# Shift rows of two softmax attentions: sixteen broadcast products per pass against four padded products, a copy and four row tiles

## Chip, cores and metric

The kernel runs on one core of one Trainium2 chip. Its time is the device time in microseconds (us), median of several executions. TensorE does the matrix products, VectorE (DVE) and ScalarE (ACT) the elementwise work and the reductions, GpSimd (POOL) slower elementwise work, SyncE (SP) issues most DMAs.

## What is computed

A decoder of two layers on x, 16 sequences of 128 tokens with 128 features. The change lies in the first layer's two softmax attentions: self-attention with projections, then attention on a context without input projections. Both have 16 heads of width 8:

```
q, k, v = x @ Wq, x @ Wk, x @ Wv           # self; the second takes ln(x), ctx, ctx
s = einsum('nqhd,nkhd->nqkh', q, k) / sqrt(8)
z = einsum('nqkh,nkhd->nqhd', softmax(s over k), v) @ Wout
```

After them come a butterfly feed-forward block, a gated linear attention, an autocorrelation attention and a mixture of experts, which the change does not touch.

## The kernel before, in words

`attention` (from L144) runs both attentions as one loop of 32 passes (V = 32), a pass being one sequence of one attention: passes 0 to 15 are self-attention, 16 to 31 the context. The 16 heads stand as 4 groups (G) of 4 heads (J); group g lives on partitions 32g to 32g+31 of q and of the masked keys `k_j` (POOL's `mask_keys`, L282) or `k_ctx`. Groups 0 and 1 are pair 0, groups 2 and 3 pair 1. [...]

A pass s has these steps on TensorE:

- `scores(s, pair)` (L569): for each group of the pair a bf16 product of 32 rows and 512 columns into `bank_s`, of which there are only two, so pair 1 waits until pair 0 has been reduced. DVE's `maximum(s, g)` (L473) reduces each to the negated row maximum of four heads, in `nmax`.
- `maxima` (L582): 16 bf16 products of 128 columns, one per head, which spread a column of `nmax` over a 128x128 block of the group's `bank_t` through the identity. Group g's four wait for the exponentials of the pass before, which read that bank, and for their own maximum.
- `shifted_scores` (L588): 16 f32 products of 32 rows and 128 columns, added to those banks, heads outside and groups inside. An f32 product is two matmul records (512 calls, 1,024 records).
- `values` (L608, L612): ACT's four exponentials (L413) of the pass before go into 16 f32 products with 32 output columns each, and the quotient of two passes before is transposed into the same bank, which releases ACT's `copy_mix` (L419).
- `mix` (L620, L624): transposes and the output product. DVE then divides (L479, L481) and adds to x (L490), and takes statistics of an earlier pass (L495).
- in 15 of the passes `fill` (L545 transposes, L550 and L553 projections) makes the next group's normalised rows, k, q or v in `bank_r`, which ACT's `copy_round` copies; ACT's `normalise` (L385) stands behind it. Self passes 0, 4, 8 hold k, 1, 5, 9 hold q, 2, 6, 10 hold v, and 3 and 7 transposes; 13, 17, 21, 25 hold transposes for q of the context.

The order of TensorE's loop body i (from L639) is:

```
shifted_scores(i); values(i); scores(i+1, 1); maxima(i+1, (0, 1))
mix(i); fill(...); maxima(i+1, (2, 3)); scores(i+2, 0)
```

ACT's body is exponentials of groups 0 and 1, `copy_mix`, exponentials 2 and 3, `copy_round`, `normalise`. Before the loop ACT also makes eight decay masks for the linear attention (L439), which need the exponential table. DVE's body is the four maxima of pass i+1 with `stats` between, `divide(i-1)`, `finish(i-2)`.

Of the kernel before, what the change touches and what calls it, by code (L numbers as in the profile page):

```python
# [14 lines left out]
BF16 = mybir.dt.bfloat16  # L15
# [7 lines left out]
T = 128  # L23
D = 128
EPS = 1e-5
G, J = 4, 4
# [80 lines left out]
class AttnMem:  # L107


    def __init__(self, core, part):  # L110
        def sb(name, shape, dt=FP32):
            return part.enter_context(core.nc.sbuf_tensor(name, shape, dt))

        self.n = sb("at_n", [T, 2, Q, D])
        self.nT = sb("at_nT", [D, Q * T])
        self.q = sb("at_q", [D, 2, Q, T])
        self.kT = sb("at_kT", [D, 2, Q, T])
        self.k_j = sb("at_k_j", [D, K_SLOTS, J, T])
        self.k_ctx = sb("at_k_ctx", [D, B, J, T])
        self.v = sb("at_v", [T, 2, Q, G * J, 32])  # L120
        self.nmax = sb("at_nmax", [T, G * J], BF16)
        self.p = sb("at_p", [T, 2, G * J, T])
        self.mix = sb("at_mix", [128, 3, T])
        self.rden = sb("at_rden", [T, G * J])
        self.o = sb("at_o", [T, G * J, DH])
        self.mask = sb("at_mask", [D, J])
        self.neg_mean = sb("at_neg_mean", [T, B])
        self.shift = sb("at_shift", [T, B])
        self.w_out = [sb(f"at_w_out{i}", [D, D]) for i in range(2)]
        self.wq, self.wk, self.wv = (sb(f"at_{w}", [D, D]) for w in ("wq", "wk", "wv"))  # L130
        self.ctx = sb("at_ctx", [T, B, D])
        self.bias = sb("at_bias", [T, D])


Q = 4
K_SLOTS = 3
GROUPS = B // Q
V = 2 * B
LO, HI = 5, 4
# [9 lines left out]
def attention(core, m, f, lin, a):  # L149
# [14 lines left out]
    nc = core.nc  # L164
    (x_in0, x_in1, x_in2, x_in3, ident_in, proj_in, mask_in, out_in, decay_in, lin_in, ctx_in, k_ctx_in, up_in,
     down_in, bias_in, small_in, made, zeroed, stat, varied, rstd, next_var, next_rstd, decay_ready, raised, normed, x_res,
     k_made, v_made, filled, copied, scored, maxed, shifted, exped, pv_done, mix_copied, mixed, rden_done, o_done,
     x_done, folded, bias_folded, bias_out, bias_back) = core.sems(
        "at",
        "x_in0 x_in1 x_in2 x_in3 ident_in proj_in mask_in out_in decay_in lin_in ctx_in k_ctx_in up_in "  # L170
        "down_in bias_in small_in made zeroed stat varied rstd next_var next_rstd decay_ready raised normed x_res "
        "k_made v_made filled copied scored maxed shifted exped pv_done mix_copied mixed rden_done o_done "
        "x_done folded bias_folded bias_out bias_back")
    x_in = (x_in0, x_in1, x_in2, x_in3)
    stage_in = core.sems("at", " ".join(f"stage_in{i}" for i in range(STAGES)))
# [37 lines left out]
    with nc.Block() as block:  # L213
# [51 lines left out]
        def _(pool):  # L265
# [66 lines left out]
            pool.memset(core.ones[:, :], 1.0).then_inc(made, 1)  # L332
            pool.wait_ge(ident_in, 16)
            pool.tensor_copy(core.ident_b[:, :], core.ident[:, :]).then_inc(made, 1)
            pool.wait_ge(made, 4)
            inverse(0)
            inverse(1)
# [4 lines left out]
            mask_keys(1)  # L342
            residual(1)
            mask_keys(2)
            inverse(3)
            step = 0
            for i in range(V):
# [30 lines left out]
        def _(act):  # L378
# [37 lines left out]
            def copy_mix(i):  # L416
# [3 lines left out]
                               bank_o[:, 0:3 * T].rearrange("p (h t) -> p h t", t=T)[:, cols, :], ACT.Copy)\  # L420
                    .then_inc(mix_copied, 1)

            act.dma_start(lin.decay[:, :], a["L1_attn_decay_log"].partition_broadcast(T)).then_inc(decay_in, 16)
            act.wait_ge(decay_ready, 1)
            act.activation(lin.decay[:, :], lin.decay[:, :], ACT.Exp, scale=-1.0).then_inc(raised, 1)
# [6 lines left out]
            for s in range(Q, 2 * Q):  # L432
                normalise(s)
            copy_round(Q)
            normalise(2 * Q)
            act.wait_ge(decay_ready, 3)
            act.wait_ge(lin_in, 48)
# [3 lines left out]
            for i in range(V + 2):  # L441
                for g in range(G):
                    if i < V:
                        exps(i, g)
                    if g == 1 and i >= 1:
                        copy_mix(i)
                if i in round_at:
                    copy_round(round_at[i])
                for s in norm_at.get(i, ()):
                    normalise(s)  # L450
# [3 lines left out]
        def _(dve):  # L454
# [15 lines left out]

            def maximum(s, g):
                dve.wait_ge(scored, G * s + g + 1)
                dve.tensor_reduce(m.nmax[:, J * g:J * g + J], bank_s[g % 2][:, :].rearrange("p (j t) -> p j t", j=J),  # L473
                                  AX.X, ALU.max, negate=True).then_inc(maxed, 1)

            def divide(s):
# [34 lines left out]
            dve.tensor_scalar(lin.decay[:, :], lin.decay[:, :], -1.0, None, ALU.mult).then_inc(decay_ready, 1)  # L511
            dve.wait_ge(lin_in, 48)
            dve.tensor_scalar(lin.gate_bias[:, :], lin.gate_bias[:, :], 0.5, None, ALU.mult).then_inc(decay_ready, 1)
            for g in range(G):
                maximum(0, g)
            for i in range(V + 2):
                for g in range(G):
                    if i + 1 < V:
                        maximum(i + 1, g)
                    if g == 1 and 0 <= i - 3:  # L520
                        stats(i - 3)
                if 0 <= i - 1 < V:
                    divide(i - 1)
                if i >= 2:
                    finish(i - 2)
                if var_at(i) is not None:
# [9 lines left out]
        def _(pe):  # L536
# [33 lines left out]
                              bf16_head(keys(s, g).rearrange("p j t -> p (j t)")), start=True, stop=True)\  # L570
                        .then_inc(scored, 1)

            def maxima(s, groups):
                if s >= V:
                    return
                for g in groups:
                    if s:
                        pe.wait_ge(exped, G * (s - 1) + g + 1)
                    pe.wait_ge(maxed, G * s + g + 1)
                    for j in range(J):  # L580
                        h = J * g + j
                        pe.matmul(bank_t[g][:, j * T:(j + 1) * T], m.nmax[:, h:h + 1].to_broadcast([T, T]),  # L582
                                  core.ident_b[:, :], start=(j == 0), stop=False, skip_group_check=True)

            def shifted_scores(s):
                for j in range(J):
                    for g in range(G):
                        mm = pe.matmul(bank_t[g][:, j * T:(j + 1) * T], keys(s, g)[:, j, :], queries(s, g),  # L588
                                       start=False, stop=(j == J - 1), skip_group_check=True)
                        if j == J - 1:  # L590
                            mm.then_inc(shifted, 1)

            def values(i):
                if i >= 2:
# [38 lines left out]
            scores(0, 0)  # L633
            fill(Q)
            scores(0, 1)
            pe.wait_ge(copied, Q)
            pe.wait_ge(made, 4)
            maxima(0, range(G))
            scores(1, 0)  # L639
            for i in range(V + 2):  # L640
                if i < V:
                    shifted_scores(i)
                if i >= 1:
                    values(i)
                scores(i + 1, 1)
                maxima(i + 1, (0, 1))
                if i >= 1:
                    mix(i)
                if i in round_at:
                    fill(round_at[i])  # L650
                maxima(i + 1, (2, 3))
                scores(i + 2, 0)


def value_slots(v):
# [1515 lines left out]
```

## Time and profile before

| | us |
|---|---|
| median of 3 runs | 579.97 (579.59 to 581.71) |
| profiled execution | 579.76 |
| its span in the profile | 578.0 |
| passes 0 to 31, first exponential of each | 24.57 to 172.47 |
| TensorE busy in the span | 470.6 (81%) |
| DVE / ACT / POOL busy in the span | 342.1 / 246.8 / 207.0 |
| TensorE's mean granted clock | 0.881 |

The profile's times count from the start of the span; 1.8 us of the execution lie outside it. [...] A line `PE ... x32 1.27` in the timeline is a merged run of 32 records that lasts 1.27 us from the first start to the last end. [...]

### The profile page before, as it was taken

What the parts mean: (1) busy time and instruction counts of PE and PEld (TensorE: products, weight loads), DVE (VectorE), ACT (ScalarE), POOL (GpSimd) and SP (SyncE); (2) the same over time, 40 slices, a digit from 0 to 9 for tenths busy, and PEclk for the clock granted to TensorE, in tenths of its full rate; (3) what the DMA queues carried; (4) which work ended last, traced back from release to release, by engine and by line L of the source; (5) the groups of instructions that cost most, each with busy time, mean ns of one, the idle gap of its engine ahead of it and who ended that gap; (6) DMA issues with size and microseconds to landing.
All of it is one profiled execution on the core that took longest, in us unless ns stands there. A gap on an engine that the chain in (4) does not pass through costs nothing. (4 is left out here: it accounts for less than half of the span.)

```text
span 578.0 us, 13410 instructions
## 1 busy us (share of the span) xinstructions
PE 470.6 (81%) x5196; PEld 376.8 (65%) x5196; DVE 342.1 (59%) x938; ACT 246.8 (43%) x530; POOL 207.0 (36%) x230
## 2 busy tenths in 40 slices
PE   2899999999994997999999997999266443499960
PEld 1587777777773676899889996878255432367640
DVE  5566777777763342666666665363777577745113
ACT  4777676666552434555455551322022200145430
POOL 3557767799403322300000001121643100557740
PEclk9899999999997897999999997898667555589995
DMA  7980322200000002000000000400003400124516
GB/s 221 384 313 32 109 78 75 76 3 2 4 2 1 0 0 84 2 0 0 0 0 0 0 0 2 105 18 1 0 1 135 162 2 0 30 74 121 146 35 222
DMA packets 26793, 35.25 MB, mean 61 GB/s; under 512 B 5292, under 2 KB 18808, under 8 KB 26488
## 3 DMA queue, kind: packets, MB, share of 16 engines
q1 hardware_dynamic: 23720, 30.28, 16.3%
q0 software_dynamic: 1280, 2.71, 1.7%
q10 hardware_dynamic: 1744, 1.58, 0.8%
q8 instruction: 35, 0.57, 0.4%
q14 instruction: 14, 0.11, 0.1%
HBM read 28.97 MB, written 5.58 MB: 60 GB/s over the span
## 5 line engine op out<-in xcount | busy, mean ns | idle before, releaser
L473 DVE TENSOR_REDUCE at_nmax<-bank 128x4 bf16<-128x512 f32 x128 | 82.4, 685 | 43.8 <-PE bank L569 43.8
L413 ACT ACTIVATE at_p<-bank 128x512 f32<-128x512 f32 x128 | 69.3, 596 | 38.1 <-PE bank L588 38.1
L95 POOL TENSOR_TENSOR var<-var,eps 128x12 f32<-128x12 f32 (+1 forms) x8 | 1.7, 210 | 176.3 <-DVE var L88 176.3
L582 PE MATMUL bank<-ident_b,at_nmax 128*128 128x128 bf16 x512 | 42.6, 221 | 4.4 <-DVE at_nmax L473 3.7
L582 PEld LDWEIGHTS bank<-ident_b,at_nmax 128*128 128x128 bf16 x512 | 30.7, 98 | 18.9 <-issue 9.3
L1687 POOL DMA_INDIRECT mo_rows<-mo_table,mo_src_row x20 | 23.2, 1159 | 44.0 <-DVE mo_dst_row L2023 39.2
L608 PE MATMUL bank<-at_p,at_v 128*32 128x128 f32 x1024 | 34.6, 276 | 0.9 <-DVE x L490 0.9
L1855 PE MATMUL bank<-mo_w,mo_h 128*128 128x128 f32 (+1 forms) x192 | 33.8, 298 | 0.3
L1855 PEld LDWEIGHTS bank<-mo_w,mo_h 128*128 128x128 f32 (+1 forms) x192 | 23.8, 175 | 12.2 <-issue 7.5
L1081 PE MATMUL bank<-li_v,li_am 128*128 128x65 f32 x256 | 30.4, 272 | 0.5 <-issue 0.5
L1081 PEld LDWEIGHTS bank<-li_v,li_am 128*128 128x128 f32 x256 | 29.9, 192 | 0.7 <-issue 0.7
L608 PEld LDWEIGHTS bank<-at_p,at_v 128*32 128x32 f32 x1024 | 26.0, 109 | 4.8 <-DVE at_o L481 1.1
L2032 DVE SCALAR_TENSOR_TENSOR mo_y<-bank,mo_rows,mo_gb 128x128 f32<-128x128 f32 (+1 forms) x24 | 7.3, 346 | 32.7 <-PE bank L1855 32.5
L1756 ACT ACTIVATE mo_h<-bank,mo_b 128x308 f32<-128x308 f32 (+1 forms) x32 | 16.7, 522 | 22.5 <-PE bank L1847 22.4
L1796 PE MATMUL bank<-mo_reached,mo_ones_b 128*128 128x56 bf16 x160 | 11.1, 228 | 18.7 <-DVE mo_reached L1946 18.4
L282 POOL TENSOR_TENSOR at_k_j<-at_kT,at_mask 128x512 f32<-128x512 f32 x16 | 16.6, 1039 | 26.0 <-PE bank L588 23.0
L921 DVE TENSOR_TENSOR li_am<-bank,li_mask 128x512 f32<-128x512 f32 x32 | 20.6, 686 | 8.8 <-PE bank L1069 8.6
L1696 POOL DMA_INDIRECT mo_planes<-mo_y,mo_dst_row x20 | 19.6, 979 | 15.7 <-DVE mo_y L2032 11.2
L1739 ACT ACTIVATE mo_xT<-bank 128x384 f32<-128x384 f32 (+1 forms) x8 | 3.5, 437 | 50.6 <-PE bank L1837 50.6
L1847 PE MATMUL bank<-mo_xT,mo_w 128*128 128x308 f32 (+1 forms) x64 | 23.9, 479 | 0.6 <-ACT mo_xT L1739 0.6
L1372 ACT ACTIVATE au_zq<-bank 128x256 f32<-128x256 f32 x16 | 6.1, 383 | 39.1 <-PE bank L1416 39.1
L1047 PEld LDWEIGHTS bank<-li_nT,li_wg 128*128 128x128 f32 x128 | 17.0, 193 | 8.2 <-issue 8.2
(279 smaller groups left out, 1224.7 us busy)
## 6 DMA issues: line engine op xcount, KB each, us to landing
fo_w<-in_up_stages SPq DMA_DIRECT2D x9, 512.0 KB, 9.4
fo_w<-in_down_stages SPq DMA_DIRECT2D x9, 512.0 KB, 4.4
at_k_ctx<-in_ctx_heads SPq DMA_DIRECT2D x1, 4096.0 KB, 21.8
mo_w<-in_L_ffn_W SPq DMA_DIRECT2D x16, 256.0 KB, 3.2
mo_planes<-mo_zeros SPq DMA_DIRECT2D x1, 2048.0 KB, 7.5
mo_table<-mo_n SPq DMA_DIRECT2D x1, 1088.0 KB, 4.0
x<-in_x SPq DMA_DIRECT2D x4, 256.0 KB, 3.5
au_ctx<-in_ctx SPq DMA_DIRECT2D x4, 256.0 KB, 3.4
```

Source lines behind the costliest of these rows:

```text
L413: act.activation(m.p[:, s % 2, J * g:J * g + J, :], bank_t[g][:, :].rearrange("p (j t) -> p j t", j=J), ACT.Exp, scale=scale).then_inc(exp ...
L473: dve.tensor_reduce(m.nmax[:, J * g:J * g + J], bank_s[g % 2][:, :].rearrange("p (j t) -> p j t", j=J), AX.X, ALU.max, negate=True).then_i ...
L582: pe.matmul(bank_t[g][:, j * T:(j + 1) * T], m.nmax[:, h:h + 1].to_broadcast([T, T]), core.ident_b[:, :], start=(j == 0), stop=False, skip ...
L608: mm = pe.matmul(bank_o[32 * c:32 * c + 32, half * T:half * T + T], m.v[:, g % 2, s % Q, h, :], m.p[:, s % 2, h, :], start=(odd == 0), sto ...
L921: dve.tensor_tensor(am[:, half * i:half * i + half, :], bank_a[i][:, :].rearrange("p (h t) -> p h t", h=half), m.mask[:, half * i:half * i ...
L1047: mm = pe.matmul(bank[:, c * T:(c + 1) * T], w[:, c * 128:(c + 1) * 128], nT[:, :], start=True, stop=True)
L1081: mm = pe.matmul(bank_num[h // half][:, i * V1:(i + 1) * V1], am[:, slot(h), :], v[:, h, :], start=True, stop=True)
L1687: pool.indirect_dma_start(out=rows[:, pair, tile, :], out_offset=None, in_=table, in_offset=bass.IndirectOffsetOnAxis(ap=src_row[:, pair, ...
L1696: pool.indirect_dma_start(out=planes, out_offset=bass.IndirectOffsetOnAxis(ap=dst_row[:, pair, tile:tile + 1], axis=0), in_=y[:, pair, til ...
L1756: act.activation(h[:, c, 0:width(e)], bank_up[c % 2][:, 0:width(e)], ACT.Silu, bias=b1[:, e, c:c + 1]).then_inc(silu_done, 1)
L1847: pe.matmul(bank_up[c % 2][:, 0:width(e)], w1[:, e % 2, c * 128:(c + 1) * 128], xT[:, e // 2 % 2, columns(e)], start=True, stop=True).then ...
L1855: mm = pe.matmul(y_bank(tile)[at, 0:D], h[:, c, cols], w2[:, e % 2, c, :], start=(c == 0), stop=(c == CH6 - 1))
```

## The change

`nmax` becomes a zero-padded tile [T, J, 128]: the maximum of head j of group g goes to column 32g of slice j (DVE writes four elements 129 apart). Per pass, `rows_of_maxima` turns it by four bf16 products of 128 columns into `bank_r` (row 32g then holds group g's maxima over queries, four heads side by side); a new ACT copy `copy_rows` brings the 128x512 bank to SBUF as bf16; `maxima` becomes one bf16 product per group, 32 rows and 512 columns, ones times that row tile. The maxima of pair 0 are computed one pass earlier, and the scores that feed them. `shifted_scores` takes pair 0 whole, then pair 1. `copy_mix` moves behind the third exponential, with `copy_rows` behind it. The rows share `bank_r` with `fill`, so each waits for the other's copy. The key slots go from 3 to 4, which adds one `mask_keys` before the loop, and POOL gets two memsets.

```diff
-        self.nmax = sb("at_nmax", [T, G * J], BF16)
+        self.nmax = sb("at_nmax", [T, J, 128], BF16)
+        self.nmax_rows = sb("at_nmax_rows", [128, J * T], BF16)
+        self.ones_b = sb("at_ones_b", [128, 128], BF16)
-K_SLOTS = 3
+K_SLOTS = 4
...
+            pool.memset(m.nmax[:, :, :], 0.0).then_inc(padded, 1)
+            pool.memset(m.ones_b[:, :], 1.0).then_inc(padded, 1)
...
             mask_keys(2)
+            mask_keys(3)
...
+            def copy_rows(s):
+                act.wait_ge(rows_made, s + 1)
+                act.activation(m.nmax_rows[:, :], bank_r[:, :], ACT.Copy).then_inc(rows_copied, 1)
...
             copy_round(Q)
+            copy_rows(0)
             normalise(2 * Q)
...
                 for g in range(G):
                     if i < V:
                         exps(i, g)
-                    if g == 1 and i >= 1:
+                    if g == 2 and i >= 1:
                         copy_mix(i)
+                    if g == 2 and i + 1 < V:
+                        copy_rows(i + 1)
...
+                rows_of = slice(32 * g, 32 * g + (J - 1) * 129 + 1, 129)
...
             for g in range(G):
                 maximum(0, g)
+            for g in range(2):
+                maximum(1, g)
             for i in range(V + 2):
-                for g in range(G):
+                for g in range(2, G):
                     if i + 1 < V:
                         maximum(i + 1, g)
-                    if g == 1 and 0 <= i - 3:
-                        stats(i - 3)
+                if 0 <= i - 3:
+                    stats(i - 3)
+                for g in range(2):
+                    if i + 2 < V:
+                        maximum(i + 2, g)
...
+            def rows_of_maxima(s, rounds_so_far):
+                if s >= V:
+                    return
+                pe.wait_ge(maxed, G * (s + 1))
+                pe.wait_ge(copied, rounds_so_far)
+                for j in range(J):
+                    mm = pe.matmul(bank_r[:, j * T:(j + 1) * T], m.nmax[:, j, :], core.ident_b[:, :],
+                                   start=True, stop=True)
+                mm.then_inc(rows_made, 1)
+
+            def maxima(s):
+                if s >= V:
+                    return
+                pe.wait_ge(rows_copied, s + 1)
+                for g in range(G):
                     if s:
                         pe.wait_ge(exped, G * (s - 1) + g + 1)
-                    pe.wait_ge(maxed, G * s + g + 1)
+                    pe.matmul(bank_t[g][:, :], m.ones_b[rows(g), :], m.nmax_rows[rows(g), :],
+                              start=True, stop=False, skip_group_check=True)
+
+            def shifted_scores(s):
+                for pair in range(2):
                     for j in range(J):
-                        h = J * g + j
-                        pe.matmul(bank_t[g][:, j * T:(j + 1) * T], m.nmax[:, h:h + 1].to_broadcast([T, T]),
-                                  core.ident_b[:, :], start=(j == 0), stop=False, skip_group_check=True)
-
-            def shifted_scores(s):
-                for j in range(J):
-                    for g in range(G):
+                        for g in (2 * pair, 2 * pair + 1):
...
             scores(0, 1)
-            pe.wait_ge(copied, Q)
             pe.wait_ge(made, 4)
-            maxima(0, range(G))
+            pe.wait_ge(padded, 2)
+            rows_of_maxima(0, Q + 1)
             scores(1, 0)
+            maxima(0)
+            scores(1, 1)
+            done_rounds = Q + 1
             for i in range(V + 2):
                 if i < V:
                     shifted_scores(i)
                 if i >= 1:
                     values(i)
-                scores(i + 1, 1)
-                maxima(i + 1, (0, 1))
+                rows_of_maxima(i + 1, done_rounds)
+                scores(i + 2, 0)
                 if i >= 1:
                     mix(i)
                 if i in round_at:
+                    pe.wait_ge(rows_copied, i + 2)
                     fill(round_at[i])
-                maxima(i + 1, (2, 3))
-                scores(i + 2, 0)
+                    done_rounds = round_at[i] + 1
+                maxima(i + 1)
+                scores(i + 2, 1)
```

## Rows read from the trace of the kernel before

**Rows 1.** Windows cut at passes' first exponentials (us; busy by engine, records; PEclk, DMA, GB/s)

```profile
78.97:172.47 93.50, 90.07 (x1798) 71.63 (x1801) 69.60 (x178) 58.75 (x118) 62.18 (x55) 1.00 0.10 30
...
83.64:88.32 4.68, 4.47 (x93) 3.51 (x97) 3.43 (x9) 2.93 (x7) 4.36 (x5) 1.00 0.03 9
...
48.53:53.66 5.13, 5.13 (x95) 3.78 (x99) 3.43 (x9) 3.53 (x7) 2.53 (x4) 1.00 0.01 3
...
24.57:28.69 4.12, 3.41 (x56) 2.45 (x60) 2.17 (x4) 2.99 (x8) 1.04 (x1) 1.00 1.15 366
28.69:33.34 4.65, 4.65 (x88) 3.50 (x87) 3.03 (x7) 3.38 (x8) 1.04 (x1) 1.00 0.98 419
33.34:38.69 5.35, 5.35 (x102) 4.47 (x105) 3.22 (x8) 3.53 (x7) 3.36 (x2) 1.00 0.85 306
```

**Rows 2.** Timeline of one plain pass, i = 17 (start us, us, engine, line)

```profile
101.05 0.40 PE L569 MATMUL bank<-at_k_ctx,at_q 32*128 32x512 bf16 x2
...
101.07 1.27 PE L588 MATMUL bank<-at_q,at_k_ctx 32*128 32x128 f32 x32
...
102.27 1.08 PE L608 MATMUL bank<-at_p,at_v 128*32 128x128 f32 x32
102.38 1.08 ACT L413 ACTIVATE at_p<-bank 128x512 f32<-128x512 f32 x2 [1.56 <-PE bank L588]
...
103.29 0.33 PE L612 MATMUL bank<-ident,at_o 128*128 128x128 f32 x1
...
103.55 0.40 PE L569 MATMUL bank<-at_k_ctx,at_q 32*128 32x512 bf16 x2
103.65 0.49 ACT L419 ACTIVATE at_mix<-bank 128x384 f32<-128x384 f32 x1 [0.19 <-PE bank L612]
...
103.98 1.29 DVE L473 TENSOR_REDUCE at_nmax<-bank 128x4 bf16<-128x512 f32 x2 [1.00 <-PE bank L569]
104.04 1.09 ACT L413 ACTIVATE at_p<-bank 128x512 f32<-128x512 f32 x2
...
104.56 0.39 PE L624 MATMUL bank<-at_w_out,at_mix 128*128 128x128 f32 x2
...
105.41 0.38 PE L582 MATMUL bank<-ident_b,at_nmax 128*128 128x128 bf16 x4 [0.21 <-DVE at_nmax L473]
...
105.73 0.40 PE L569 MATMUL bank<-at_k_ctx,at_q 32*128 32x512 bf16 x2
```

**Rows 3.** Timeline of TensorE in the linear attention: two row groups, then full rows

```profile
230.19 1.16 PE L1069 MATMUL bank<-li_phi_q,li_phi_k 64*128 64x128 f32 x16
231.28 1.16 PE L1047 MATMUL bank<-li_nT,li_wk 128*128 128x128 f32 x8
```

**Rows 4.** Timeline of TensorE at the end of pass 5, which holds a fill

```profile
51.80 0.61 PE L582 MATMUL bank<-ident_b,at_nmax 128*128 128x128 bf16 x8
...
52.34 0.40 PE L569 MATMUL bank<-at_k_j,at_q 32*128 32x512 bf16 x2
```

**Rows 5.** Timeline before the loop, and of the first pass

```profile
0.82 0.20 POOL L332 MEMSET ones<- 128x128 f32 x1
...
6.20 0.20 POOL L269 TENSOR_TENSOR var<-var,eps 128x4 f32<-128x4 f32 x1 [1.27 <-DVE var L468]
...
19.93 0.60 ACT L393 ACTIVATE at_nT<-bank 128x512 f32<-128x512 f32 x1 [0.81 <-PE bank L545]
...
20.25 1.29 DVE L473 TENSOR_REDUCE at_nmax<-bank 128x4 bf16<-128x512 f32 x2 [1.46 <-PE bank L569]
20.42 0.48 ACT L385 ACTIVATE at_n<-x,at_shift,rstd 128x128 f32<-128x128 f32 x1
...
22.21 2.44 ACT L439 ACTIVATE li_mask<-li_gap,li_decay 128x128 f32<-128x128 f32 x8
```

**Rows 6.** Windows around the fall of the clock before the loop (columns as in rows 1)

```profile
17.33:20.73 3.40, 1.61 (x16) 0.97 (x14) 1.76 (x3) 2.59 (x7) 2.11 (x3) 1.00 1.03 417
...
20.74:24.15 3.41, 3.18 (x45) 2.70 (x44) 2.09 (x4) 3.38 (x9) 2.10 (x4) 0.50 1.04 369
```

More of the change, by code:

```diff
@@ L166, in attention @@
      down_in, bias_in, small_in, made, zeroed, stat, varied, rstd, next_var, next_rstd, decay_ready, raised, normed, x_res,
-     k_made, v_made, filled, copied, scored, maxed, shifted, exped, pv_done, mix_copied, mixed, rden_done, o_done,
+     padded, rows_made, rows_copied, k_made, v_made, filled, copied, scored, maxed, shifted, exped, pv_done, mix_copied, mixed, rden_done, o_done,
      x_done, folded, bias_folded, bias_out, bias_back) = core.sems(
@@ L171, in attention @@
         "down_in bias_in small_in made zeroed stat varied rstd next_var next_rstd decay_ready raised normed x_res "
-        "k_made v_made filled copied scored maxed shifted exped pv_done mix_copied mixed rden_done o_done "
+        "padded rows_made rows_copied k_made v_made filled copied scored maxed shifted exped pv_done mix_copied mixed rden_done o_done "
         "x_done folded bias_folded bias_out bias_back")
@@ L472, in maximum @@
                 dve.wait_ge(scored, G * s + g + 1)
-                dve.tensor_reduce(m.nmax[:, J * g:J * g + J], bank_s[g % 2][:, :].rearrange("p (j t) -> p j t", j=J),
+                rows_of = slice(32 * g, 32 * g + (J - 1) * 129 + 1, 129)
+                dve.tensor_reduce(m.nmax[:, :, :].rearrange("t j r -> t (j r)")[:, rows_of], bank_s[g % 2][:, :].rearrange("p (j t) -> p j t", j=J),
                                   AX.X, ALU.max, negate=True).then_inc(maxed, 1)
@@ L513, in _ @@
             dve.tensor_scalar(lin.gate_bias[:, :], lin.gate_bias[:, :], 0.5, None, ALU.mult).then_inc(decay_ready, 1)
+            dve.wait_ge(padded, 1)
             for g in range(G):
                 maximum(0, g)
+            for g in range(2):
+                maximum(1, g)
             for i in range(V + 2):
-                for g in range(G):
+                for g in range(2, G):
                     if i + 1 < V:
                         maximum(i + 1, g)
-                    if g == 1 and 0 <= i - 3:
-                        stats(i - 3)
+                if 0 <= i - 3:
[3 more added lines that the diff above has]
+                        maximum(i + 2, g)
                 if 0 <= i - 1 < V:
@@ L571, in scores @@
                         .then_inc(scored, 1)
-            def maxima(s, groups):
+            def rows_of_maxima(s, rounds_so_far):
                 if s >= V:
                     return
-                for g in groups:
+                pe.wait_ge(maxed, G * (s + 1))
[9 more added lines that the diff above has]
+                for g in range(G):
                     if s:
                         pe.wait_ge(exped, G * (s - 1) + g + 1)
-                    pe.wait_ge(maxed, G * s + g + 1)
+                    pe.matmul(bank_t[g][:, :], m.ones_b[rows(g), :], m.nmax_rows[rows(g), :],
+                              start=True, stop=False, skip_group_check=True)
+            def shifted_scores(s):
+                for pair in range(2):
                     for j in range(J):
-                        h = J * g + j
-                        pe.matmul(bank_t[g][:, j * T:(j + 1) * T], m.nmax[:, h:h + 1].to_broadcast([T, T]),
-                                  core.ident_b[:, :], start=(j == 0), stop=False, skip_group_check=True)
-            def shifted_scores(s):
-                for j in range(J):
-                    for g in range(G):
[L588 to L591, printed above, removed]
+                        for g in (2 * pair, 2 * pair + 1):
+                            mm = pe.matmul(bank_t[g][:, j * T:(j + 1) * T], keys(s, g)[:, j, :], queries(s, g),
+                                           start=False, stop=(j == J - 1), skip_group_check=True)
+                            if j == J - 1:
+                                mm.then_inc(shifted, 1)
             def values(i):
```

## The prediction

> **What bounds the kernel now.** I began with windows cut at the first exponential of passes. Passes 11 to 30 last 93.50 us, 4.675 each; a plain pass takes 4.68, one with a k, q or v fill 5.13 [rows 1]. TensorE shows 90.07 us busy there, DVE 69.60, ACT 58.75. [...] Let T = 101.05 be the start of the scores that stand just ahead of L588. Then:
>
> - L588 follows at once, L608 at T+1.22, L612 at T+2.24, the scores of the next pair (L569) at T+2.50;
> - DVE begins its two reductions 0.43 later and ends them at T+4.22;
> - the last four L582 products were waiting for just that (the releaser in the row is DVE, not ACT, whose fourth exponential ended at 105.13) and start at T+4.36;
> - 0.32 later come the next scores, at T+4.68, and with them the next T.
>
> So the loop is TensorE up to L569, then DVE 1.73 us with TensorE partly idle behind it, then four L582. ACT has room.
>
> **What goes.** Sixteen L582 products. Only the last four are on the loop: in the same order, scores follow them 0.32 later [rows 2]. The other twelve lie in the time in which DVE reduces, and cost nothing in a plain pass (at 0.06 each, 0.7, were TensorE the limit there: eight take 0.61 [rows 4], four 0.38). In a fill pass all eight of the second pair stand behind the fill and cost 0.54 (51.80 to 52.34) [rows 4].
>
> **What comes, plain pass.** Step by step from T:
>
> 1. The scores ahead of L588 are now those of groups 2 and 3, and L588 begins with groups 0 and 1. The pair whose rows the scores occupy starts late by their 512 columns, four times 0.06, less the weight load of the others. That was pair 0, now it is pair 1. The last record ends where it ended, and L608 again starts at T+1.22.
> 2. The order pair by pair. The price between its bounds is the largest unknown. 32 records of L588 take 1.27 [rows 2]; eight full-row records of the same length take 1.16, sixteen on two row groups also 1.16 [rows 3]. [...]
> 3. After L612 four bf16 products of 128 columns, at L582's 0.06, then the scores of pair 0: the scores move from T+2.50 to T+2.72. Their waits (all maxima of pass i+1, the last copy of `bank_r`) are over: DVE starts those maxima at T+0.5 and ends at T+1.8.
> 4. DVE's two reductions: +0.43, +1.30, so T+4.45. Four elements written 129 apart instead of side by side: 0 (the reduction reads 512 and writes 4). `divide` and `finish` (0.28 each after a 0.25 reciprocal) come behind and end about 0.5 after the next T, so the next maxima start 0.1 later than they could, which the 0.4 us of slack in step 3 takes.
> 5. The scores of pair 1 wait for DVE alone. L582 started 0.14 after DVE's end; a bare wait before the loop took 0.05. So next T at 4.50 to 4.56, I take 4.52. L588 stands behind this wait.
> 6. ACT: exponentials at T+1.22, 1.71, 2.19, `copy_mix` at T+2.67 (its data at T+2.60), done 3.17; `copy_rows` at T+3.06, 0.60 as the 512-column copy [rows 5], done 3.66; fourth exponential T+3.55 to 4.15. TensorE's `mix` is released at T+3.2 and its last L624 starts at T+3.61, as now (104.67). The row tiles of groups 0 to 2 run then, group 3's at T+4.2, on its own rows, 0.21. All end before 4.52. So ACT has 0.3 of slack.
>
> That is 4.68 to 4.52, -0.155, for the 20 passes 11 to 30 and the self passes 3 and 7; the transposes that six of them hold (four records, 0.46) lie in the wait for DVE, which ends at 4.45 where they end at 4.2: 22 x -0.155 = **-3.4**.
>
> **Fill passes 4, 5, 6, 8, 9, 10.** The fill ends at T+4.59 now (51.80 less 47.21) and then too, since L624 stands still. Behind it came eight L582 and the change of shape, 0.54. Now a change of shape, 0.09, and one 512-column row tile per group, side by side, 0.22: 4.90 for 5.13. 6 x -0.23 = **-1.4**. The fill's wait for `copy_rows` (T+3.66) is over when `mix` is (T+3.72).
>
> **Before the loop.** DVE's maxima of pass 0 end at 21.54. Then four products at the low clock (0.11 each) to 22.2, `copy_rows` to 22.85. ACT stands in that wait, and behind it are `normalise(8)`, the table load and the eight masks: they start at 22.75 and not at 20.42 [rows 5], so the first exponential moves from 24.57 to 26.9, **+2.3**. The scores of pass 1, pair 1, wait for DVE until 24.1, and L588 behind them ends before that. POOL's memsets (0.20 for 128x128, so up to 1.0 together) lie in its wait for DVE until 6.20 (else up to 1.0 more before the loop); the fourth `mask_keys` in its wait for pass 0 (else 1.04). POOL's later keys wait for the k copy of their own pass, about 4 us later, but are needed two passes on; it is busy 62.18 of 93.50. Passes 0 to 2 take 4.12, 4.65 and 5.35 now [rows 1]; I get 4.53, 4.85 and 4.90, since the fill of pass 0 waits for `copy_rows` behind three exponentials: **+0.15**.
>
> [...]
>
> **End.** `copy_mix` moves behind one exponential more, 0.07 after its data: **+0.1**. DMAs: none added or moved.
>
> Sum: -3.4 -1.4 +2.3 +0.15 +0.5 +0.1 = -1.75, from 579.76 to 578.0. The profiled execution is 0.2 under the median, so 578.2 for the median, -0.3%.
>
> **Rivals.**
>
> - *Pair 1 does not start beside pair 0.* Place: L588. L608 starts up to 0.8 later, everything to the next T with it, in 31 passes: +24.8, so 603; if group 2 waits for half of pair 0, 591. It decides from 0.15 us, little more than one step, since above that a plain pass is longer than 4.68. For it: the trace shows overtaking only between groups that alternate every second record; a short queue per row group would do that and fail here. Against: the span shown, 13 places and the weight loads between them, is near what is needed. [...] Chance 0.20.
> - *A shorter handover.* The new T waits for one semaphore and no exponential: 0.05 instead of the 0.07 more that I put in, in 28 passes, -1.6, and no extra clock stretch, -0.5: 576.1 (-0.66%). For it: the bare waits before the loop. Against: nothing near it in the loop. Chance 0.14.
> - *ACT closes the loop.* If `copy_rows` takes over 0.3 more than a 512-column copy, or the third exponential waits for pair 1, each further 0.1 is 3 us; with 0.2, 584. Against: 0.60 in three lines that copy such a bank. Chance 0.04.
>
> **How the numbers follow.** Forecast 0.62. 0.5% is 2.9 us, about what a measurement here can tell from no change. Around -1.8 with 0.03 a pass of doubt (1 us) and 1 to 2 us at the start, the forecast gives faster 0.20, same 0.41, slower 0.01. The second rival adds 0.14 faster, the first 0.18 slower and 0.02 same, the third 0.03 slower and 0.01 same: 0.34, 0.44, 0.22. The forecast's own range is 575 to 581. The range 573.5 to 590 leaves out the upper half of the first rival (0.10) and some 0.06 below.
>
> **What would show it.** Right: L588 32 records in 1.3 to 1.4, L608 1.2 after the scores, first exponentials 4.5 apart, DVE at TensorE's side as the releaser of the scores, the first at 26.9. Wrong: L588 near 2 us; ACT as releaser of the row tiles with TensorE idle; POOL as releaser of scores; PEclk 0.50 inside the loop.

## The result, and the profile after

| us | before | after |
|---|---|---|
| median on one chip | 579.78 (577.08 to 581.71) | 594.9 (591.79 to 596.64) |
| profiled execution | 579.76 | 591.79 |
| its span | 578.0 | 590.0 |
| first exponential of pass 0 / 3 / 11 / 31 | 24.57 / 38.69 / 78.97 / 172.47 | 27.06 / 44.08 / 85.46 / 183.80 |
| feed-forward block begins | 182.62 | 194.53 |

The ratio of the medians is 1.0263, with a 95% interval of 1.0209 to 1.0316: slower, by 15 us. The profiled execution of the kernel after is the fastest of its four, so the traces show 12.0 of the 15 us. They all arise before the feed-forward block, and the first exponentials date them: +2.5 before the loop, +2.9 in passes 0 to 2, +1.1 in passes 3 to 10, +4.8 in passes 11 to 30, +0.6 behind the last exponential.

The windows of the kernel after, with the columns of [rows 1]: 19 passes (11 to 29), one plain pass, passes 0 to 2, and two windows around the fall of the clock. PEclk is the share of TensorE's full clock that was granted: at 1.00 the L582 products of [rows 2] start 0.055 apart, at 0.50 those of pass 0 in the kernel before (21.08 to 21.30) start 0.107 apart. A plain pass takes 4.94 where it took 4.68. TensorE's records cover nearly all of it, 4.91, as before, where they cover 90.07 of 93.50 [rows 1]. They overlap, each L582 recorded as 0.22 long with the next one starting 0.055 behind it, so that this share alone names no bound.

```profile
85.46:179.25 93.79, 93.29 (x1559) 67.27 (x1557) 65.02 (x166) 65.47 (x133) 60.99 (x53) 1.00 0.10 30
110.14:115.08 4.94, 4.91 (x85) 3.48 (x83) 3.34 (x10) 3.42 (x8) 4.64 (x4) 1.00 0.33 111
...
27.06:33.48 6.42, 5.79 (x44) 3.27 (x44) 2.57 (x4) 3.48 (x9) 1.04 (x1) 0.50 1.00 424
33.48:38.80 5.32, 5.32 (x84) 3.62 (x84) 2.42 (x7) 3.94 (x8) 1.04 (x1) 0.93 0.69 274
38.80:44.08 5.28, 5.25 (x93) 4.35 (x93) 3.25 (x9) 4.03 (x9) 3.35 (x2) 1.00 0.66 226
17.15:20.56 3.41, 1.19 (x8) 0.52 (x6) 1.61 (x3) 2.55 (x6) 2.09 (x3) 1.00 1.02 413
20.56:34.22 13.66, 11.02 (x90) 7.29 (x90) 6.16 (x10) 8.83 (x20) 4.30 (x6) 0.50 1.00 370
```

The timeline of one plain pass, to be laid beside [rows 2]. Here T = 108.94; L588 is now the scores, L598 the padded products, L609 the row tiles, L616 the shifted scores, L636 and L640 the values, L430 the new copy:

```profile
108.94 0.40 PE L588 MATMUL bank<-at_k_ctx,at_q 32*128 32x512 bf16 x2
...
108.94 1.72 PE L616 MATMUL bank<-at_q,at_k_ctx 32*128 32x128 f32 x32
...
110.14 1.58 ACT L418 ACTIVATE at_p<-bank 128x512 f32<-128x512 f32 x3 [1.26 <-PE bank L616]
...
110.60 1.08 PE L636 MATMUL bank<-at_p,at_v 128*32 128x128 f32 x32
...
111.61 0.33 PE L640 MATMUL bank<-ident,at_o 128*128 128x128 f32 x1
...
111.77 0.39 PE L598 MATMUL bank<-ident_b,at_nmax 128*128 128x128 bf16 x4
111.97 0.49 ACT L424 ACTIVATE at_mix<-bank 128x384 f32<-128x384 f32 x1 [0.26 <-PE bank L640]
...
112.09 0.40 PE L588 MATMUL bank<-at_k_ctx,at_q 32*128 32x512 bf16 x2
112.36 0.59 ACT L430 ACTIVATE at_nmax_rows<-bank 128x512 bf16<-128x512 f32 x1
...
112.53 1.29 DVE L486 TENSOR_REDUCE at_nmax<-bank 128x4 bf16<-128x512 f32 x2 [1.56 <-PE bank L588]
...
113.11 0.77 PE L609 MATMUL bank<-at_nmax_rows,at_ones_b 32*128 32x512 bf16 x4
...
113.87 0.10 PEld L588 LDWEIGHTS bank<-at_k_ctx,at_q 32*128 32x128 bf16 x2 [0.29 <-DVE at_nmax L486]
```

One row is off: the 32 shifted scores take 1.72 and not 1.27, so the values start at T+1.66 where L608 started at T+1.22. Everything behind keeps the distances of the forecast: scores of pair 0 at T+3.15, DVE 0.44 later, its end at 113.82, the scores of pair 1 0.05 behind it. That is the forecast's pass plus 0.43.

In the raw times of the single records of this pass, groups 0 and 1 start their first records at 108.945 and 108.952, the second 0.21 later, and from there one every 0.11. The first weights of group 2 come at 109.504, right behind the fifth records of groups 0 and 1 (109.493 and 109.500). So the stream stood still until then. At that moment each of those groups had one record running and three waiting, and all 16 records of pair 0 had been passed on. This gave the theory that the experiments test (a row group being the 32 rows of the array on which one group's products run): **a row group takes one running record and three waiting ones; a fourth waiting record stops the whole stream, other row groups' records included.**

### The profile page after: what moved, and what is told of

It reads as the page before. It is cut to its first block and busy times, and to the rows that moved or that the text cites. A ratio compares the mean times of both kernels' runs of the same rounds, so it can differ in the third digit from the quotient of the medians.

```text
span 590.0 us, 12880 instructions
## 1 busy us (share of the span) xinstructions
PE 481.4 (82%) x4940; PEld 375.3 (64%) x4940; DVE 340.5 (58%) x938; ACT 262.6 (45%) x562; POOL 207.4 (35%) x232
## 3 DMA queue, kind: packets, MB, share of 16 engines
q0 software_dynamic: 1280, 2.71, 1.6%
## 5 line engine op out<-in xcount | busy, mean ns | idle before, releaser
L636 PE MATMUL bank<-at_p,at_v 128*32 128x128 f32 x1024 | 34.6, 276 | 0.9 <-DVE x L503 0.9
L616 PE MATMUL bank<-at_q,at_k_j 32*128 32x128 f32 x512 | 29.2, 298 | 0.0
L636 PEld LDWEIGHTS bank<-at_p,at_v 128*32 128x32 f32 x1024 | 26.0, 109 | 4.9 <-DVE at_o L494 1.1
L616 PEld LDWEIGHTS bank<-at_q,at_k_j 32*128 32x128 f32 x512 | 27.8, 203 | 0.3
L616 PE MATMUL bank<-at_q,at_k_ctx 32*128 32x128 f32 x512 | 27.5, 283 | 0.0
L1829 PE MATMUL bank<-mo_reached,mo_ones_b 128*128 128x56 bf16 x160 | 11.1, 228 | 18.7 <-DVE mo_reached L1979 18.6
L616 PEld LDWEIGHTS bank<-at_q,at_k_ctx 32*128 32x128 f32 x512 | 24.5, 186 | 0.0
```

The lines of the kernel that those rows point to most:

```text
L636: mm = pe.matmul(bank_o[32 * c:32 * c + 32, half * T:half * T + T], m.v[:, g % 2, s % Q, h, :], m.p[:, s % 2, h, :], start=(odd == 0), sto ...
L1829: mm = pe.matmul(bank_c[:, 0:TRIALS * E6], ones_b[:, :], reached[:, b, :, :].rearrange("t j e -> t (j e)"), start=(b == 0), stop=(b == B - 1))
```

## The experiments

**1. The change with the old order of the shifted scores.**

```diff
-                for pair in range(2):
-                    for j in range(J):
-                        for g in (2 * pair, 2 * pair + 1):
+                for j in range(J):
+                    for g in range(G):
```

> The changed kernel with one part undone: the shifted scores run over heads outside and all four groups inside, as before the change. Theory A (the pair order is what costs, since groups 2 and 3 are let in only when groups 0 and 1 have three records each left): L616's 32 records take 1.27 to 1.38 us and not 1.72, a plain pass 4.50 and not 4.94, and the whole falls by 31 x 0.43 = 13 us to about 579. Rival B (the chain through the copied rows, the row tiles and ACT closes the pass at 4.9 whatever L616 takes): L616 falls to 1.3, but a pass stays at 4.9 and the time at 592 to 595.

Measured: 579.06 (577.19 to 583.96) against 580.68, ratio to before 0.998 (0.995 to 1.002). TensorE's timeline and windows cut at first exponentials:

```profile
86.74 0.40 PE L588 MATMUL bank<-at_k_j,at_q 32*128 32x512 bf16 x2
86.75 1.29 PE L615 MATMUL bank<-at_q,at_k_j 32*128 32x128 f32 x32
87.96 1.08 PE L635 MATMUL bank<-at_p,at_v 128*32 128x128 f32 x32
88.97 0.33 PE L639 MATMUL bank<-ident,at_o 128*128 128x128 f32 x1
89.14 0.39 PE L598 MATMUL bank<-ident_b,at_nmax 128*128 128x128 bf16 x4
89.46 0.40 PE L588 MATMUL bank<-at_k_j,at_q 32*128 32x512 bf16 x2
...
91.24 0.40 PE L588 MATMUL bank<-at_k_j,at_q 32*128 32x512 bf16 x2
```

```profile
87.94:92.44 4.50, 4.41 (x83) 3.04 (x81) 3.34 (x10) 3.30 (x8) 4.34 (x7) 1.00 0.27 92
101.44:106.13 4.69, 4.56 (x83) 3.03 (x81) 4.03 (x11) 3.30 (x7) 4.20 (x5) 1.00 0.02 5
```

The values are back at T+1.22, and a plain pass takes 4.50; a pass with a k, q or v fill takes 4.91 to 4.95. So the order of two nested loops makes the whole loss from pass 3 on: passes 3 to 30 take 129.1 here, 139.7 in the change and 133.8 before. The second window shows a smaller one that I had not counted. In every fourth pass DVE also works out the variance of four sequences, behind `finish` and ahead of the next maxima. Before pass 15's window that takes from 100.79 to 101.48, so that the maxima, which DVE otherwise begins before the first exponential, all fall into the window (busy 4.03 and not 3.34) and end at 102.77. The padded products wait for them and start at 102.82, 2.57 behind their scores and not 2.40, and the pass takes 4.69. Pass 19 does the same, and pass 7 takes 4.80 where pass 3 takes 4.56; pass 11 does not show it (4.56). In a pass of 4.94 that hides.

**2. The kernel before with the new order alone.**

```diff
-                for j in range(J):
-                    for g in range(G):
+                for pair in range(2):
+                    for j in range(J):
+                        for g in (2 * pair, 2 * pair + 1):
```

> The kernel before with the pair order alone. Theory A: pair 0 here also waits 0.2 us for its rows, which the scores of pair 0 hold, and pair 1 enters only at the fifth record of pair 0, so L588 takes 1.27 + 5 x 0.11 = 1.8 us and all of it is on the path: 31 x 0.55 = 17 us more, 597. Rival B: the order alone costs under 3 us in the kernel before, since its passes were closed by DVE's reductions.

Measured: 600.21 (599.17 to 601.96), ratio 1.036 (1.030 to 1.042).

```profile
105.88 0.40 PE L569 MATMUL bank<-at_k_j,at_q 32*128 32x512 bf16 x2
106.11 1.62 PE L589 MATMUL bank<-at_q,at_k_j 32*128 32x128 f32 x32
107.66 1.08 PE L609 MATMUL bank<-at_p,at_v 128*32 128x128 f32 x32
...
111.11 0.40 PE L569 MATMUL bank<-at_k_ctx,at_q 32*128 32x512 bf16 x2
```

The values start 1.78 behind the scores where [rows 2] have 1.22: +0.56, five steps of 0.11, and the plain pass goes from 4.68 to 5.24. It is five steps here and four in the change (0.44), because there the scores hold pair 1's rows, and pair 1 starts late anyway, while here they hold pair 0's, and pair 0 starts late itself. In the profile the first exponential of pass 31 is 24.1 later than before. The 31 passes at 0.56 make 17.4 of that. Most of the rest is in pass 3, which takes 9.67 where pass 7 takes 5.27: it has a hole of TensorE and a stretch at a granted clock of 0.50 behind it (last section). Pass 0 takes 6.74, 2.1 over what the order explains, at 0.50 for nearly all of it (20.36 to 30.60).

**3. The kernel before, group by group:** all eight records of a group in a row.

```diff
-                for j in range(J):
-                    for g in range(G):
+                for g in range(G):
+                    for j in range(J):
```

> The kernel before with the shifted scores run group by group, all eight records of a group in a row. It asks how far the array looks ahead. If each row group has a short queue of its own (three records waiting, then the stream stops), group g+1 enters at the fifth record of group g, four steps later each time: 12 + 8 steps and one for the held rows, about 2.5 us for the 32 records. If one queue of about eight waiting records is shared, groups 1, 2 and 3 enter after 0, 4 and 7 steps: 15 steps and one, about 2.0 us. Strict order would give 32 steps, 3.7 us.

Measured, one execution: 638.61.

```profile
110.56 0.40 PE L569 MATMUL bank<-at_k_j,at_q 32*128 32x512 bf16 x2
110.80 2.71 PE L588 MATMUL bank<-at_q,at_k_j 32*128 32x128 f32 x32
113.44 1.08 PE L608 MATMUL bank<-at_p,at_v 128*32 128x128 f32 x32
...
116.92 0.40 PE L569 MATMUL bank<-at_k_j,at_q 32*128 32x512 bf16 x2
```

The span tells the limits apart. Strictly one behind the other, 32 steps would be some 3.7; a limit on all waiting records together gave 2.0, one per row group 2.5. Measured 2.71, nearest to the last, and the single records say where the 0.2 come from. Group 0 starts at 110.797, group 1 at 111.245, group 2 at 111.799 and group 3 at 112.354, each of the last three within 6 ns of the fifth record of the group ahead. That is four steps, then five and five, since the first record of a group takes two steps (0.22 to the second in group 1), except in group 0, which had waited for the scores; the last group needs eight more. 22 steps of 0.11 and the 0.27 of a record are 2.7. So of the limits it is the one per row group, at the size that experiment 2 and the records gave; the step that I had not counted was found after the run. On the path, from the scores to the values, the order costs 1.66 (2.88 for 1.22). A plain pass takes 6.33.

**4. Experiment 1, with ACT's masks moved from before the loop into passes 16 to 23.**

```diff
-            for h in range(H4):
-                act.activation(lin.mask[:, slot(h), :], lin.gap[:, :], ACT.Exp, ...)
...
+                if 16 <= i < 16 + H4:
+                    h = i - 16
+                    act.activation(lin.mask[:, slot(h), :], lin.gap[:, :], ACT.Exp, ...)
```

> e1 and ACT's eight decay masks taken from before the loop into passes 16 to 23, where ACT has room. Theory A: the first exponential comes at 24.6 to 25 and not at 27, the hole of TensorE behind it is gone and with it the low clock of the first passes: passes 0 to 2 take about 14 us and not 17, and the whole is 4 to 5 us under e1, about 574.5. Rival B: the low clock of the first passes does not come from that hole; then only 2.3 us go, and the clock row still shows 0.5 until about 34.

Measured: 581.36 (577.67 to 582.44), ratio 1.000 (0.996 to 1.004). A miss. ACT before the loop:

```profile
23.04 0.60 ACT L430 ACTIVATE at_nmax_rows<-bank 128x512 bf16<-128x512 f32 x1 [2.11 <-PE bank L599]
23.54 0.48 ACT L390 ACTIVATE at_n<-x,at_shift,rstd 128x128 f32<-128x128 f32 x1
27.11 1.28 ACT L418 ACT_TABLE_LOAD   x1 [3.09 <-PE bank L616]
28.40 1.57 ACT L418 ACTIVATE at_p<-bank 128x512 f32<-128x512 f32 x3
```

The first exponential came at 28.40, later than in experiment 1 (27.52). With the masks gone it waits for the shifted scores, at TensorE's low clock (0.50), until 27.11, only 0.4 less. And the exponential table, which the masks had loaded in passing (in the kernel before 1.28 from 20.92, ahead of the first mask), is now loaded behind that wait: 1.28 on the path. The masks were hardly the bound at the start; they covered the table load and the slow scores. TensorE's low clock lasts from 18.63 to 35.70, much as in experiment 1 (18.78 to 35.85), so taking the masks away did not shorten it.

**5. Experiment 1 with the start of the kernel before:** the maxima of pass 0 by 16 broadcast products, no `copy_rows(0)`, and the scores of pass 1, pair 1, behind the first shifted scores.

```diff
-            copy_rows(0)
...
-            rows_of_maxima(0, Q + 1)
+            maxima_of_first()
             scores(1, 0)
-            maxima(0)
-            scores(1, 1)
...
                 if i < V:
                     shifted_scores(i)
+                if i == 0:
+                    scores(1, 1)
```

> e1 (all four groups interleaved) and the start of before: the maxima of pass 0 are spread by the sixteen broadcast products straight from the padded tile, ACT has no copy of rows ahead of its masks, and the shifted scores of pass 0 stand ahead of the scores of pair 1 of pass 1. Theory A (the start cost 2.5 us by ACT's wait and some 3 more by the low clock that came with TensorE's hole): first exponential at 24.6, pass 0 about 4.8 and not 6.4, the clock row back at 1.0 by 24 to 28, passes of 4.50 after that, and the whole 5 to 6 us under e1, about 574, 1% faster than before. Rival B: the low clock comes whatever the start does, and only 3 us of the start are won: 577.

Measured: 575.77 (573.12 to 578.78) against 578.91, ratio 0.993 (0.990 to 0.997): 0.7% faster than before, with an interval that leaves out 1. The first exponential is at 24.54 as in the kernel before; the plain pass stays at 4.50. Pass 0 takes 6.31 and not the 4.8 expected, since half of it runs at the low clock:

```profile
20.74:24.16 3.42, 3.18 (x45) 2.73 (x44) 2.08 (x4) 3.39 (x9) 3.07 (x5) 0.50 1.05 365
24.16:27.57 3.41, 1.66 (x16) 0.67 (x10) 2.19 (x4) 3.00 (x7) 0.00 (x0) 1.00 1.11 345
27.57:30.98 3.41, 3.41 (x40) 2.37 (x38) 1.69 (x3) 1.10 (x3) 1.04 (x1) 0.50 1.06 453
```

TensorE did 1.66 us of work in the second stretch and had a granted clock of 0.50 in the third, as behind the 1.61 of [rows 6]. What leaves the second stretch thin is 1.40 in which the padded products wait for DVE's maxima, and 0.36 in which the fill of pass 0 waits for `copy_rows`.

**6. The change with that start, and its own order pair by pair.**

```diff
-            copy_rows(0)
...
-            rows_of_maxima(0, Q + 1)
+            maxima_of_first()
```

> The changed kernel with the same start and its own pair order. Theory A: 5 to 6 us under the changed kernel, 588 to 589, and passes of 4.94 unchanged. Rival B: 591.

Measured: 590.87 (589.97 to 592.07), ratio 1.018 (1.012 to 1.024). The first exponential is at 24.54, yet passes 0 to 2 take 8.38, 6.96 and 5.27, at the low clock (0.50) from 20.89 to 37.95, so that pass 3 begins at 45.16, where the change has 44.08. The plain pass is 4.94. In the profiled executions the early start gained nothing (spans 589.6 and 590.0), since the low clock took it back. The medians, 590.87 here and 594.9 for the change, leave room for a gain, but the intervals of the two ratios overlap.

**7. The kernel before, in blocks of two heads:** four records of each group, pair 0 and pair 1 in turn.

```diff
-                for j in range(J):
-                    for g in range(G):
+                for two in range(2):
+                    for pair in range(2):
+                        for j in (2 * two, 2 * two + 1):
+                            for g in (2 * pair, 2 * pair + 1):
```

> The kernel before with the shifted scores in blocks of two heads: heads 0 and 1 of pair 0, the same of pair 1, then heads 2 and 3. A group's records now come four at a time, one running and three waiting, which a queue of three waiting records per row group still takes. So L588 stays at 1.27 to 1.4 us, a plain pass at 4.67 to 4.8 and the time within 3 us of before. If what counts is the distance in the stream, or if any run of more than two records of a group stops the others, L588 takes 1.5 or more.

Measured, one execution: 587.88.

```profile
108.74 0.40 PE L569 MATMUL bank<-at_k_ctx,at_q 32*128 32x512 bf16 x2
108.98 1.17 PE L590 MATMUL bank<-at_q,at_k_ctx 32*128 32x128 f32 x32
110.08 1.08 PE L610 MATMUL bank<-at_p,at_v 128*32 128x128 f32 x32
```

The values start at T+1.34, one step behind the 1.22 of [rows 2], and the plain pass takes 4.80. The scores hold the rows of pair 0, so none of its four records runs, three wait, and the fourth stops the stream until the rows come free; pair 1, whose rows are free, starts with pair 0. A block of four is one too many there, and one step is what it costs. By the first exponential of pass 31 the profile is 9.5 behind that of before. 31 passes of 0.12 make 3.7 of it, pass 3 makes 5.1, taking 9.94 where pass 7 takes 4.83 (a hole and a stretch at a granted clock of 0.50 behind it, last section), and pass 2 some 0.8.

**8. Experiment 5 with the scores ahead of the padded products** in the passes without a fill, `copy_rows` behind the fourth exponential there, and the padded maxima doubled.

```diff
-                rows_of_maxima(i + 1, done_rounds)
-                scores(i + 2, 0)
+                if i in round_at or i == 0:
+                    rows_of_maxima(i + 1, done_rounds)
+                    scores(i + 2, 0)
+                else:
+                    scores(i + 2, 0)
+                    rows_of_maxima(i + 1, done_rounds)
...
-                    if g == 2 and i + 1 < V:
+                    if g == (2 if i in round_at else 3) and i + 1 < V:
                         copy_rows(i + 1)
```

> This is e5_all4_start with one more change in the passes without a fill: the scores of the next pass but one, pair 0, stand ahead of the four padded products, and copy_rows stands behind the fourth exponential. The padded maxima are doubled, since they are now written while the older ones may still be read; passes with a fill keep their order. Theory: in a plain pass DVE closes the loop, and it can begin when the scores of pair 0 can. Ahead of the four products these begin at T+2.50 and not at T+2.72, so DVE would end at T+4.23. The row tiles then wait for copy_rows, which ACT ends at T+4.15 to 4.2 behind the fourth exponential, and they take 0.21, so the next T is at 4.3 to 4.45 where e5 has 4.50. In some 16 passes that is 1 to 3 us under e5's 575.8: 573.5 to 574.5. Rival: ACT, which now has copy_rows last, closes the pass, or the padded products with their changes of shape push the mix and the fourth exponential back; then a plain pass stays at 4.50 or more and the time at 575.8 to 577.

Measured: 574.46 (572.04 to 575.76) against 580.86, ratio 0.989 (0.984 to 0.994). It is the lowest ratio of all, but its interval overlaps that of experiment 5. Its timeline, where L597 are the padded products and L616 the row tiles:

```profile
103.16 1.57 ACT L418 ACTIVATE at_p<-bank 128x512 f32<-128x512 f32 x3 [1.05 <-PE bank L622]
...
104.50 0.40 PE L587 MATMUL bank<-at_k_ctx,at_q 32*128 32x512 bf16 x2
...
104.83 0.40 PE L597 MATMUL bank<-ident_b,at_nmax 128*128 128x128 bf16 x4
104.93 1.29 DVE L485 TENSOR_REDUCE at_nmax<-bank 128x4 bf16<-128x512 f32 x2 [0.95 <-PE bank L587]
...
105.47 0.62 ACT L430 ACTIVATE at_nmax_rows<-bank 128x512 bf16<-128x512 f32 x1
...
106.15 0.40 PE L616 MATMUL bank<-at_nmax_rows,at_ones_b 32*128 32x512 bf16 x4 [0.32 <-ACT at_nmax_rows L430]
```

A plain pass takes 4.35. DVE ends at 106.22 and ACT's copy at 106.09, so the two now close the pass together. Passes 11 to 30 are 2.4 shorter than in experiment 5, 0.15 for most of the 16 without a fill and 0.33 for the two with DVE's variance work; 1.6 of it is given back ahead of pass 11, 1.0 in passes 0 and 1 (12.14 against 11.12), where the low clock lasts longer. So the traces date only some 0.8 of the gain over experiment 5 before the last exponential; the other 1.8 of the profiled difference lies behind the loop, in work that neither touches, and is not the swap's.

## Why the prediction was wrong, and where it was right

**The step that failed is step 2 of the plain pass, the order pair by pair, for which I took 0.** The sentence was "I take 0, since 18 is near 13 and strict order is at 0". The measured price is 0.43 a pass on the path (L616 1.72 for 1.27), half of the bound of 0.8. The trace of before did show that records of later groups overtake: by the raw times of [rows 2], pair 1 starts at 101.072 and pair 0, first in the stream, at 101.294; what I made of that, a distance in the stream of which 18 places would be nearly as easy as 13, was the wrong measure. What counts is how many records wait for the same row group. With groups in turn that number stays small whatever the distance. With all eight records of a group ahead of the other pair's first it passes three, and the stream stops for four to five steps (0.44 in the change, 0.56 in experiment 2). Experiments 1 and 2 put the price on the order alone, experiments 3 and 7 fit the count.

The **first rival** had the place, the mechanism in its first form ("a short queue per row group would do that and fail here") and, in its half form, the time: 591, where the median is 594.9 and the profiled execution 591.79. I gave it 0.20. Its evidence was in the same sentence as the forecast's, and the likeness of 13 and 18 was no reason to hold it below the forecast: the order of before never sends a group more than two records between those of another pair. An unknown that costs 25 us at one end and nothing at the other should have set the chances.

The strict order of the stream, from which I took the upper bound of 0.8, did not hold between row groups: experiment 1 has 1.29 for 32 records of which adjacent ones need the same rows, where step 2 puts strict order at 2.04, experiment 3 has 2.71 where strict order would give 3.7. The change itself shows that the freedom has an end, with 1.72.

Of the 13.7 us between the forecast's sum of -1.75 and the 11.9 that the first exponentials show, passes 3 to 30 make 10.7, the order's price; passes 0 to 2 make 2.25, the start 0.2 and the end 0.5.

**Clock and passes 0 to 2:** forecast +0.15 and +0.5, measured +2.9. This is the second term that was mis-sized. No run shows the +0.5 for the clock, which was my estimate; the runs showed the following in its place. I asked whether the hole behind the first exponential would bring the clock down once more, and took it for granted that the clock would be back by then, as before. It was not: TensorE did 1.19 us of work in 17.15 to 20.56 and then had a granted clock of 0.50 until 34.22, 13.66 us and not 3.41 as in the kernel before. Pass 0, 2.3 longer, adds up from its timelines, first that of the kernel before with the k projection of its fill:

```profile
25.91 1.08 PE L553 MATMUL bank<-at_nT,at_wk 128*128 128x512 f32 x2
```

and the same projection in the kernel after:

```profile
29.12 2.08 PE L572 MATMUL bank<-at_nT,at_wk 128*128 128x512 f32 x2 [0.63 <-ACT at_nmax_rows L430]
```

The fill starts 2.06 behind the first exponential instead of 1.34 (+0.7, the wait for `copy_rows`), takes 1.0 longer at the low clock, and the shifted scores behind it 1.0 longer (2.33 to the next exponential against 1.31); the old products behind the fill, 0.46, are gone. I had priced the wait and not the clock under it. Why the low clock lasts for 13.66 us in one kernel and for 3.41 twice in experiment 5 stays open. That TensorE had too little to do is not the whole answer: in experiment 2 it was busy in all of the 10.24 us at the low clock.

```profile
20.36:30.60 10.24, 10.24 (x80) 7.36 (x79) 4.24 (x7) 7.21 (x17) 3.54 (x6) 0.50 1.10 398
```

**Right**, by the same traces:

- Step 1: the burst still ends at T+1.22 when the scores are those of the other pair (experiment 1).
- Step 3: padded products ahead of the scores put them at T+2.72 (experiment 1).
- Steps 4 and 5: DVE 0.43 behind the scores and 1.30 long, next T at 4.50. The forecast gave 4.50 to 4.56 and took 4.52; the bare wait costs 0.05, as in the second rival. That rival's price was wrong: 0.05 for 0.07 in 28 passes is 0.6 and not 1.6.
- Step 6: ACT does not close the pass, `copy_rows` takes 0.59. The third rival falls.
- Fill passes: forecast 4.90, 4.91 in experiment 1. Passes 3 to 30 together: forecast -4.8, -4.7 in experiment 1.
- First exponential: forecast +2.3, measured +2.5. Not because of the masks alone, as experiment 4 showed.
- Missed, small: DVE's variance work, which uses up the slack of step 3 (+0.2 in three passes without the slow order), and +0.6 for the tail where I had 0.1.

With the failed step taken out, experiment 1 is at -0.2% (-0.5 to +0.2), where the forecast had -0.3%. That agreement of the totals is partly luck. In experiment 1's profile the last first exponential comes at 173.53, 1.1 later than before, where the forecast's terms put it 1.9 earlier: the start and passes 0 to 2 cost 5.8 and not 2.95. That profiled execution (583.96) was also the slowest of its ten, and no trace shows one of the others. The loop from pass 3 on is what bears the forecast out.

## What to carry to other kernels

When matmuls on different row groups are to run side by side, deal them out group by group in turn; here two records of a group at a time cost nothing (a burst of 1.27 to 1.29), all eight ahead of the other groups' cost 0.43 to 1.66 us a burst on the path. When a trace shows overtaking, ask for the quantity that limits it, and price the bounds before choosing by likeness. And before a loop begins, look at what an early instruction covers: here a table load of 1.28. Look at the stretches in which TensorE has little to do as well: behind 1.19, 1.61 and 1.66 us of work in 3.4 its granted clock was 0.50 here.

## What the runs showed of the hardware

- By the single records of the change and of experiment 3, a row group of TensorE held one running and three waiting f32 records of 32 rows and 128 columns; one more stopped records of free row groups as well. The spans by order: groups in turn 1.27, blocks of two heads one step late, pair by pair 1.62 and 1.72, group by group 2.71. Other shapes and types were not tried.
- Experiments 2 and 7 have a hole of TensorE in pass 3, of 2.41 and 3.12 us. In the profile of experiment 7 it is

```profile
43.88 0.42 PE L610 MATMUL bank<-at_p,at_v 128*32 128x128 f32 x6 [3.12 <-issue]
```

TensorE waited for nothing that the profile shows, in the middle of 32 like products, and behind the hole its granted clock was 0.50 for 3.41 us (from 44.78, and from 47.67 in experiment 2), which is most of what else pass 3 lost. The profiles of before and after have no such hole there. In both holes one packet of the DMA queue for instructions lies, 16 KB in 0.88 us: it began at 41.55 in experiment 7 and at 43.85 in experiment 2, and TensorE went on 1.45 and 1.47 us behind its end. So I take the holes for a wait for instructions; no run tested it, and why the packet came late is open.
- In experiment 3 the clock fell inside a busy loop: passes 21, 28 and 30 took 9.41, 7.52 and 7.47 us where the others take 6.33. They have no hole; the granted clock was 0.50 from 163.92 for 6.83 us, and for 3.41 us from 211.71 and from 225.36:

```profile
160.51:163.92 3.41, 3.19 (x41) 2.90 (x40) 2.46 (x7) 1.70 (x4) 3.33 (x4) 1.00 0.02 5
163.92:170.75 6.83, 6.83 (x64) 5.21 (x64) 2.04 (x5) 2.27 (x5) 6.53 (x5) 0.50 0.00 0
```

TensorE's records cover 3.19 of the 3.41 us before the fall. No other profile has such a fall behind pass 2 without a hole ahead of it; the cause was not tested.
- In experiment 4 the exponential's table was loaded in front of the first exponential but behind its wait for the shifted scores, from 27.11, 1.28 us.
- At the start, passes 0 and 1 took 8.77 and 8.89 us in the two kernels whose low clock (0.50) lasted 3.41 us (before and experiment 7). In the others it lasted 6.8 to 17.1 us, and those passes took 11.1 us or more: 11.12 in experiment 5, 12.14 in experiment 8, 15.34 in experiment 6. The order does not sort them: 11.75 in the change and 12.00 in experiment 1.
